# A lighter share of the attention's normalisation for GpSimd, and two dense steps ahead of the attention stage

## What was changed

In R, VectorE now adds the residual and applies the ReLU itself; GpSimd starts at the sum for the mean. GpSimd keeps centred values, deviations and reciprocals in two slots, and scales a pair after the next pair's centring and a gather, not before; VectorE's reciprocal moves behind the next pair's products, ScalarE's root behind its tanh, the store of a pair one pair later. Two of the 40 dense steps run alone ahead of R, and O3 has them in the pairs 1 to 8. The edge types are loaded when these two are stored. The functions of the dense steps are moved up unchanged.

```diff
@@ -45,12 +45,13 @@
 DW = DK * D
 
 
-DFIRST = {"O1": 0, "O2": 1 + PAIRS, "O3": 2 + 2 * PAIRS}
+EARLY = 2
+DFIRST = {"R": 0, "O1": EARLY, "O2": EARLY + 1 + PAIRS, "O3": EARLY + 2 + 2 * PAIRS}
 ZW = 4 + 2 * D
 SRC, DST = 4, 4 + D
 FIRST = 4
-DALONE = {"O1": 2, "O2": 2, "O3": 0}
-DWOVEN = range(1, 11)
+DALONE = {"R": EARLY, "O1": 2, "O2": 2, "O3": 0}
+DWOVEN = range(1, 11 - EARLY)
 DSTEPS = DFIRST["O3"] + DALONE["O3"] + len(DWOVEN)
 DSTRIDE = (N - 128 * DK) // (DSTEPS - 1)
 DSHIFT = N - 128 * DK - (DSTEPS - 1) * DSTRIDE
...
         sw = sb("sw", [128, PT])
+        sums_r = sb("sums_r", [128, PT, 16])
         lost = sb("lost", [128, 2, PT])
...
@@ -417,12 +419,17 @@
                     c = RING * r + j
                     if not last(c + 1):
                         load_types(c + 1)
-                    if not (isinstance(c, int) and c < 2):
-                        store_table("R", tab_r, c - 2, j, chunk(Z, c - 2, DST))
+                    if not (isinstance(c, int) and c < 3):
+                        store_table("R", tab_r, c - 3, 1 - j, chunk(Z, c - 3, DST))
+            dense_load(0)
+            for k in dense_alone("R"):
+                dense_load(k + 1)
+                dense_store(k)
+            sp.wait_ge(d_out, 16 * EARLY)
             load_types(0)
-            dense_load(0)
-            rounds(sp, r_round)
-            for c in (PAIRS - 2, PAIRS - 1):
+            for r in range(ROUNDS):
+                r_round(r)
+            for c in (PAIRS - 3, PAIRS - 2, PAIRS - 1):
                 store_table("R", tab_r, c, c % RING, chunk(Z, c, DST))
...
@@ -502,44 +509,49 @@
 
             def halves_sum(w, to):
 
-                nc.gpsimd.tensor_tensor(yc[:, PT:, 0:16], w[:, :, 0:16], w[:, :, 16:], ALU.add)
+                nc.gpsimd.tensor_tensor(w[:, :, 0:16], w[:, :, 0:16], w[:, :, 16:], ALU.add)
                 for n in (8, 4, 2):
                     pool.drain()
-                    nc.gpsimd.tensor_tensor(yc[:, PT:, 0:n], yc[:, PT:, 0:n], yc[:, PT:, n:2 * n], ALU.add)
+                    nc.gpsimd.tensor_tensor(w[:, :, 0:n], w[:, :, 0:n], w[:, :, n:2 * n], ALU.add)
                 pool.drain()
-                return nc.gpsimd.tensor_tensor(to[:, 0:PT].unsqueeze(2), yc[:, PT:, 0:1], yc[:, PT:, 1:2], ALU.add)
+                return nc.gpsimd.tensor_tensor(to.unsqueeze(2), w[:, :, 0:1], w[:, :, 1:2], ALU.add)
 
             def center_r(c):
 
-                w = y[:, PT * (c % 2):PT * (c % 2 + 1)]
+                e = slice(PT * (c % 2), PT * (c % 2 + 1))
                 pool.wait_ge(summed_r, c + 1)
-                nc.gpsimd.tensor_scalar(w, w, 0.0, None, ALU.max)
+                nc.gpsimd.tensor_tensor(sums_r[:, :, :], y[:, e, 0:16], y[:, e, 16:], ALU.add)
+                for n in (8, 4, 2):
+                    pool.drain()
+                    nc.gpsimd.tensor_tensor(sums_r[:, :, 0:n], sums_r[:, :, 0:n], sums_r[:, :, n:2 * n], ALU.add)
                 pool.drain()
-                nc.gpsimd.tensor_tensor(w, w, Z[:, c, :, DST:], ALU.add)
-                pool.drain()
-                halves_sum(w, ysum)
+                nc.gpsimd.tensor_tensor(ysum[:, 0:PT].unsqueeze(2), sums_r[:, :, 0:1], sums_r[:, :, 1:2], ALU.add)
                 pool.drain()
                 nc.gpsimd.tensor_scalar(ysum[:, 0:PT], ysum[:, 0:PT], 1.0 / D, None, ALU.mult)
                 pool.drain()
-                nc.gpsimd.tensor_tensor(yc[:, 0:PT], w, over(ysum[:, 0:PT]), ALU.subtract).then_inc(centered["R"], 1)
+                nc.gpsimd.tensor_tensor(yc[:, e], y[:, e], over(ysum[:, 0:PT]), ALU.subtract)
                 pool.drain()
-                nc.gpsimd.tensor_tensor(yc[:, PT:], yc[:, 0:PT], yc[:, 0:PT], ALU.mult)
+                nc.gpsimd.tensor_tensor(y[:, e], yc[:, e], yc[:, e], ALU.mult)
                 pool.drain()
-                halves_sum(yc[:, PT:], yvar).then_inc(var_set["R"], 1)
+                if c >= 2:
+                    pool.wait_ge(std_set["R"], c - 1)
+                halves_sum(y[:, e], yvar[:, e]).then_inc(var_set["R"], 1)
+                pool.drain()
 
             def scale_r(c):
+                e = slice(PT * (c % 2), PT * (c % 2 + 1))
                 pool.wait_ge(root_set, c + 1)
-                nc.gpsimd.tensor_tensor(Z[:, c, :, DST:], yc[:, 0:PT], over(yr[:, 0:PT]), ALU.mult).then_inc(stored["R"], 1)
+                nc.gpsimd.tensor_tensor(Z[:, c, :, DST:], yc[:, e], over(yr[:, e]), ALU.mult).then_inc(stored["R"], 1)
                 pool.drain()
 
             for c in range(AHEAD):
                 gather_r(c)
             for c in range(PAIRS - 1):
-                if c:
-                    scale_r(c - 1)
                 center_r(c)
                 if c + AHEAD < PAIRS:
                     gather_r(c + AHEAD)
+                if c:
+                    scale_r(c - 1)
             scale_r(PAIRS - 2)
...
+            dense_turned(0)
+            for k in dense_alone("R"):
+                dense_square1(k)
+                dense(k)
+            act.wait_ge(d_out, 16 * EARLY)
...
-            def deviation(c):
-
+            def deviation(c, slot):
+
+                e = slice(PT * slot, PT * (slot + 1))
                 hold(act, var_set["R"], c + 1)
-                nc.scalar.activation(ystd[:, 0:PT], yvar[:, 0:PT], ACT.Sqrt, bias=eps[:, 0:1], scale=1.0 / D).then_inc(std_set["R"], 1)
+                hold(act, root_set, c - 1)
+                nc.scalar.activation(ystd[:, e], yvar[:, e], ACT.Sqrt, bias=eps[:, 0:1], scale=1.0 / D).then_inc(std_set["R"], 1)
 
             def root_last():
-                act.wait_ge(centered["R"], PAIRS)
+                act.wait_ge(centered["R"], 1)
                 nc.scalar.activation(yq[:, 0:PT], yc[:, 0:PT], ACT.Square).then_inc(squared["R"], 1)
-                deviation(PAIRS - 1)
+                deviation(PAIRS - 1, 0)
 
             def r_round(r):
                 for j in range(RING):
@@ -698,38 +742,13 @@
                     if not last(c + 1):
                         hold(act, summed_r, c)
                         fetch_r(c + 1, (j + 1) % RING)
-                    if not (isinstance(c, int) and c == 0):
-                        deviation(c - 1)
                     if not last(c + 1):
                         squash(c + 1)
+                    if not (isinstance(c, int) and c == 0):
+                        deviation(c - 1, 1 - j)
             rounds(act, r_round)
             root_last()
...
+            for k in dense_alone("R"):
+                for part in (dense_first, dense_spread1, dense_norm1, dense_second, dense_spread2, dense_norm2):
+                    part(k)
+                settle()
...
             def invert(c):
 
                 if c >= 0:
+                    e = slice(PT * (c % 2), PT * (c % 2 + 1))
                     dve.wait_ge(std_set["R"], c + 1)
-                    v.reciprocal(yr[:, 0:PT], ystd[:, 0:PT]).then_inc(root_set, 1)
+                    if c >= 2:
+                        dve.wait_ge(stored["R"], c - 1)
+                    v.reciprocal(yr[:, e], ystd[:, e]).then_inc(root_set, 1)
 
             def norm_last(c):
 
@@ -1188,15 +1258,17 @@
                     v.tensor_tensor(ca[:, :, :], qs[:, :, CO - D:], over(att[:, 1], BASES), ALU.mult).then_inc(q_used, 1)
                     settle()
                     basis("R", c, j, BASES, xb_set_r, xb_used_r)
+                    invert(c - 2)
                     sum_in_blocks(c)
                     sum_over_blocks(c)
                     sum_out(c)
                     if c < PAIRS - 1:
+                        v.tensor_tensor(agg[:, :, :], agg[:, :, :], cur[:, j], ALU.add)
+                        settle()
                         if c >= 2:
-                            dve.wait_ge(centered["R"], c - 1)
-                        v.tensor_tensor(y[:, PT * j:PT * (j + 1)], agg[:, :, :], cur[:, j], ALU.add).then_inc(summed_r, 1)
+                            dve.wait_ge(var_set["R"], c - 1)
+                        v.scalar_tensor_tensor(y[:, PT * j:PT * (j + 1)], agg[:, :, :], 0.0, Z[:, c, :, DST:], ALU.max, ALU.add).then_inc(summed_r, 1)
                         dots(c + 1)
-                        invert(c - 1)
                         settle()
...
+            for k in dense_alone("R"):
+                dense(k)
+            pe.wait_ge(d_set, EARLY)
```

More of the change, by code:

```diff
@@ L646, in _, with dense_turned, dense_square1, dense @@
             rounds(act, b_round)
+            def dense_turned(k):
+                hold(act, d_turned, k + 1)
+                hold(act, d_prod, k)
+                copy(dxt[:, 0:512], bank[0][:, :])
+                copy(dxt[:, 512:], bank[1][:, 0:DW - 512]).then_inc(d_xt, 1)
+            def dense_square1(k):
+                hold(act, d_c1, k + 1)
+                nc.scalar.activation(dq, db, ACT.Square).then_inc(d_q1, 1)
+            def dense(k):
+                hold(act, d_v1, k + 1)
+                nc.scalar.activation(dstd[:, :], dvar[:, :], ACT.Sqrt, bias=eps[:, 1:2], scale=(1.0 + EPS) / D).then_inc(d_s1, 1)
```

(131 more changed lines are left out.)

## The program it belongs to

```python
x = _layernorm(x + _L0_gnn_ref(...))                       # graph convolution, batch norm, ReLU
x = _layernorm(x + _L1_gnn_ref(x, ..., etype))             # relational attention
x = _layernorm(x + _L2_gnn_ref(x, edge_index, ew))         # three propagation steps, clipped
x = _layernorm(x + _L3_gnn_ref(x, ...))                    # tensor product
...
# _L1_gnn_ref
x, y, c = h[src], h[dst], w_comp[etype]
msg = jnp.einsum('eb,ebo->eo', c, jnp.einsum('ei,bio->ebo', x, weight))
a = jnp.tanh(jax.nn.relu(jnp.sum((x @ A1_w.T + A1_b) * (y @ A2_w.T + A2_b + rel_emb[etype]), -1) / scale))
nei = jax.ops.segment_sum(a[:, None] * msg, dst, num_segments=N)
curr = h[src[last_e]] @ self_loop_weight
return jax.nn.relu(jnp.where((in_deg > 0)[:, None], nei + curr, 0.0))
```

## Where the time went without the edit

| | us |
|---|---|
| profiled execution | 2714.72 |
| its span | 2712.9 |
| VectorE, GpSimd, TensorE, ScalarE busy | 1721.0, 1892.9, 972.9, 458.0 |
| last row of B set by VectorE, first gather of R | 898.75, 902.3 |
| first and last instruction of VectorE in R | 936.44, 1379.6 |
| first gather of O1 | 1383.64 |
| VectorE in R, 1110 to 1175 (two pairs) | 53.56 busy of 65 |
| its first pair in R, 936.44 to 964.54 | 28.1 |
| the twelve pairs behind it, to 1345.85 | 381.3, 31.8 each |
| two dense steps alone, 1384.25 to 1409.34 | 25.1 |
| O3: a pair with a dense step on VectorE, 2097.63 to 2118.83 | 21.2 |
| O3: pairs without, 2160.89 to 2172.81 to 2184.36 | 11.9, 11.6 |
| first gather of H | 2200.15 |

### Its profile

One profiled execution on the slowest core, in us unless ns is written; L12 is line 12 of the kernel. 1 busy time (PEld: TensorE's weight loads), 2 busy tenths in 40 slices (PEclk: granted clock), 3 DMA queues, 4 the chain that ended last, 5 costly groups with the idle time before them and its releaser, 6 DMA issues.

```text
span 2712.9 us, 22266 instructions
## 1 busy us (share of the span) xinstructions
PE 972.9 (36%) x5713; PEld 686.6 (25%) x5713; DVE 1721.0 (63%) x3673; ACT 458.0 (17%) x931; POOL 1892.9 (70%) x2002
## 2 busy tenths in 40 slices
PE   0360000011138487777743333333022123433331
PEld 0360000011138354444422222222011112221221
DVE  3200000177759488888878887888788858877652
ACT  0120000000016233333311111111122101111100
POOL 6777777777741577777557776777677747777776
PEclk9985555555558688888855555555555556666665
DMA  5980000011102211111112222222222111111100
GB/s 110 193 288 13 2 2 2 8 15 14 15 5 34 61 28 42 36 36 36 25 39 65 65 65 60 65 60 56 41 52 65 43 18 19 22 19 19 18 13 11
DMA packets 216508, 120.68 MB, mean 44 GB/s; under 512 B 165684, under 2 KB 196002, under 8 KB 216417
## 3 DMA queue, kind: packets, MB, share of 16 engines
q1 hardware_dynamic: 154209, 95.91, 13.3%
q0 software_dynamic: 56448, 23.80, 6.1%
q10 hardware_dynamic: 5760, 0.02, 0.1%
HBM read 70.36 MB, written 52.04 MB: 45 GB/s over the span
## 4 chain that ended last, share of the span: by engine, by line
POOL 54%; issue 25%; DVE 9%; POOLq 6%; DVEq 2%; PE 1%; ACT 1%; DMA 1%; SPq 0%; ACTq 0%
POOL Z L454 26%; POOL P L454 14%; POOL aug L480 7%; POOL out L559 7%; POOLq L507 2%; DVEq L795 2%; PE bank L1442 1%; POOLq L519 1%; DVE ysum L1098 1%; POOLq L517 1%; DVE turned_ L922 1%; DVE yvar L1104 1%; POOLq L533 1%; DVE yc L1101 1%; POOLq L527 1%
## 5 line engine op out<-in xcount | busy, mean ns | idle before, releaser
L454 POOL DMA_INDIRECT P<-tab_o,i_safe x392 | 385.6, 984 | 147.2 <-issue 124.1
L454 POOL DMA_INDIRECT Z<-tab_b,i_ptr x196 | 199.5, 1018 | 139.9 <-DMA tab_b<-Z 78.1
L454 POOL DMA_INDIRECT Z<-tab_o,i_ptr x196 | 190.4, 972 | 89.1 <-issue 89.1
L454 POOL DMA_INDIRECT P<-tab_r,i_safe x196 | 193.0, 984 | 69.9 <-issue 61.1
L559 POOL DMA_INDIRECT out<-P,i_out x196 | 195.9, 999 | 59.7 <-issue 59.7
L1409 PE MATMUL banks<-wide 128*32 128x33 f32 x784 | 45.5, 244 | 533.4 <-DVE wide L1048 533.4
L454 POOL DMA_INDIRECT Z<-x,i_dst x196 | 187.2, 955 | 69.9 <-issue 63.6
L454 POOL DMA_INDIRECT Z<-aug,i_src x196 | 190.4, 971 | 63.1 <-issue 61.1
L480 POOL DMA_INDIRECT aug<-trow,i_aug x196 | 189.8, 969 | 61.1 <-issue 61.1
L1023 DVE TENSOR_TENSOR sw<-dinv,Z 128x14 f32<-128x14 f32 x14 | 2.8, 199 | 355.1 <-DMA Z<-aug,i_src 355.1
L1149 DVE TENSOR_REDUCE msg<-wide 128x64 f32<-128x1024 f32 (+1 forms) x196 | 191.5, 977 | 2.0
(11 more groups left out here) (286 smaller groups left out, 3166.6 us busy)
## 6 DMA issues: line engine op xcount, KB each, us to landing
aug<-wide SPq DMA_DIRECT2D x31, 450.0 KB
dx<-x SPq DMA_DIRECT2D x40, 320.0 KB, 3.2
out<-wide SPq DMA_DIRECT2D x40, 320.0 KB, 2.4
wide<-x SPq DMA_DIRECT2D x31, 400.0 KB
wide<-etype SPq DMA_DIRECT2D x13, 896.0 KB, 5.0
tab_o<-P SPq DMA_DIRECT2D x28, 224.0 KB, 2.1
P<-tab_o,i_safe POOLq DMA_INDIRECT x392, 2.4
tab_o<-Z SPq DMA_DIRECT2D x28, 224.0 KB, 3.3
```

What stands on the lines that cost most here:

```text
L454: nc.gpsimd.indirect_dma_start(to(t), None, table, bass.IndirectOffsetOnAxis(ap=index[:, c, t:t + 1], axis=0), bounds_check=limit, oob_is_ ...
```

## Timing with the edit

Change in run time: -1.2%.

The changed kernel takes 2683.15 us (median of 4 runs, 2682.38 to 2684.08) beside 2714.42 us of the kernel before (4 runs, 2710.47 to 2718.66): ratio 0.988, 95% interval 0.9868 to 0.9892, 31 us faster. The range forecast ended at 2695 us.

What follows compares the result with a forecast made beforehand. The prediction took GpSimd to bound the attention stage before and VectorE after, at 29.9 us a pair. It summed +2 us there and -12 us in O3 on 2715.8 to about 2707 us, range 2695 to 2721 us.

Steps and rivals of the forecast that it cites:

- That GpSimd was the bound, and what it would lose: Attention stage: GpSimd sets the pace at 32.5 us a pair; without two operations its loop falls to about 29.4 us.
- That VectorE would become the bound: Attention stage: VectorE's loop of 29.9 us, against GpSimd's 29.4 us, becomes the bound; a pair gains 1.9 us.
- That VectorE's loop would take 29.9 us a pair: Attention stage: first pair's 28.1 us, 0.75 us for the new step, about 2 us of TensorE waits, some GpSimd disturbance.
- The front: Ahead of attention: two dense steps make VectorE begin near 960 us, 24 us later; faster pairs give back about 22 us.
- The third propagation stage: O3: two fewer dense steps free 18.6 us on VectorE; about 12 us count, then the gathers bound.
- The way to a slower kernel: Attention: VectorE keeps to 31.2 us, TensorE at lower clock; stage 18 us later, kernel 2722 us; chance of slower 0.12.

## Review

### Why the prediction was wrong

The main cause of the measured 31 us: in the attention stage GpSimd held VectorE, since ScalarE takes the root of GpSimd's variance and VectorE waits for that root and for the tanh behind it. GpSimd's loop fell from 32.5 to 29.2 us a pair when VectorE took the ReLU and the residual's addition over, and ScalarE's waits for it shrank from 42.7 us in 11 pairs to 4.4 us in one. With the two operations simply left out of the kernel before, and nothing else touched, the attention stage lost 35.3 of its 480.5 us and the kernel took 2678.1 us beside 2715.2. In the changed kernel the attention stage gives 19 of the 31 us; the other 12 come from the third propagation stage, which has two dense steps less.

- **That GpSimd was the bound, and what it would lose: right.** Forecast was a loop of 29.4 us, measured 29.2 on average over eight rounds. The operations that stay became shorter too, at first: GpSimd's squaring of a pair took 1042 ns before and 934 ns in the first rounds after.
- **That VectorE would become the bound: right as far as the trace shows.** Until its last pair (4.4 us) neither TensorE nor ScalarE nor VectorE waits for GpSimd any more, and GpSimd waits for VectorE's sums in its last two rounds (2.5 and 5.9 us). But GpSimd's arithmetic still slows VectorE: with GpSimd's centring nearly left out, the stage was another 6.6 us shorter.
- **That VectorE's loop would take 29.9 us a pair: wrong, the step that failed.** In the changed kernel it went at 26.8 to 27.7 us for nine pairs and at 28.7 to 30.5 us for the last four. Over the twelve pairs behind the first that is 28.1 us on average (987.90 to 1325.14) instead of 29.9, or 21.6 us, and 2.1 us on the first (26.8 instead of 28.9). This is nearly the whole miss: VectorE's last pair starts 20.7 us earlier than before, where the forecast had it about 2 us later. With GpSimd's centring nearly left out, its pace was 27.6 us on average over the same twelve, with the new step in it.
- **Where the 29.9 us came from.** The prediction added to a first pair of 28.1 us 0.75 us for the new step, about 2 us of waits for TensorE and some disturbance by GpSimd's arithmetic. (The first three terms alone make 30.9, so the 29.9 us is not their sum.) The waits and the disturbance belong to a stretch in which VectorE was held at GpSimd's 32.5 us, and mostly go when it is not held: over four pairs the waits ahead of the products fell from 8.2 to 1.8 us. The new step measured 0.63 us. The kernel before came near the right figure in its first two pairs, 28.1 and 28.0 us, before ScalarE's first wait for GpSimd; the dense steps ahead of the old loop gave 28.0, 26.9, 27.9 and 26.7 us.
- **The front: VectorE's start was right, its price wrong.** Forecast near 960 us, measured 961.09, 24.7 us later, and all of it is in VectorE's own sum. But 24 us is not what the two dense steps cost, since an earlier VectorE does not keep its lead: GpSimd spends that time on its first gathers and waited only 13.7 us; with the dense steps moved alone the attention stage grew by 9.3 us (480.5 to 489.8), and with the new loop too (452.0 to 461.3). With the new loop and no dense steps ahead of it, VectorE started 29.1 us earlier than in the changed kernel and took 29.5 instead of 28.1 us a pair; no wait for GpSimd explains that, and what ties the two paces together there is open.
- **The third propagation stage: right.** Forecast -12 us, measured -11.7 (285.6 to 274.0), with VectorE then waiting 6.00 us for the last gather, as foreseen.
- **The way to a slower kernel** was a VectorE at 31.2 us a pair because of TensorE's lower clock. TensorE's clock was granted at 0.87 of full speed over four pairs of the changed kernel (1070.2 to 1180.5) instead of 0.82 (1119.9 to 1249.6 before), and VectorE's waits for it fell from 19.2 to 5.2 us in the stage.

The new order (scaling behind the gather, reciprocal behind the next products, root behind the tanh) brings little: with the lighter share in the old order the kernel had ratio 0.9892 (0.9876 to 0.9909) against 0.988 (0.9868 to 0.9892), and the attention stage took 463.1 instead of 461.3 us. The two halves of the change are unequal: the loop alone has ratio 0.9886, the dense steps alone 0.9987, since the 9.3 us that they cost ahead of the attention stage nearly use up the 12 us that they save at the end of the third propagation stage.

### What to carry to other kernels

Waits, slow instructions and clock spells of an engine, read while another engine holds it back, are not all its own: take its free pace from a stretch in which it runs ahead (here the first two pairs of the stage), and don't carry the rest into the sum. An engine whose idle time reads "issue" alone need not be the bound: look as well for who waits for it in every round, through other engines too (here ScalarE, 42.7 us before and 4.4 us after). While it is the bound, a microsecond off its loop counts once a round, and a delay counts only by what it makes that engine wait. When two engines' loops are as close as 27.5 and 29 us, work out both loops, and how far one may run ahead before it meets the other.

### What the runs showed of the hardware

**GpSimd's arithmetic slows VectorE's instructions with two inputs in SBUF and its small copies, not its reductions and not its products from PSUM.** The timeline of the kernel before, where both meet:

```profile
1119.64 1.15 POOL L526 TENSOR_TENSOR yc<-yc 128x448 f32<-128x448 f32 x1 [0.16 <-issue]
1119.92 1.35 DVE L1155 TENSOR_TENSOR msg<-wide 128x448 f32<-128x448 f32 x1
1120.93 0.86 POOL L505 TENSOR_TENSOR yc<-yc 128x224 f32<-128x224 f32 x1
1121.35 0.62 DVE L1157 TENSOR_REDUCE att<-msg 128x14 f32<-128x448 f32 x1
```

The product of two SBUF tensors takes 1.35 us instead of 0.62, the reduction right behind it its usual 0.62 us, and GpSimd's own two take 1.15 and 0.86 us instead of 0.93 and 0.66. The products with a PSUM input keep to 0.69 us before and after the change. Copies of 32x2 elements, with one input, are slowed too. In the kernel after:

```profile
1258.95 1.72 POOL L534 TENSOR_TENSOR y<-yc 128x448 f32<-128x448 f32 x1
1260.02 1.65 DVE L947 COPY blk<-turned_ 32x2 f32<-32x2 f32 x4
```

The four copies take 0.67 us at their shortest and 1.65 us here, and GpSimd's squaring 1.72 instead of 0.93 us (a two-input instruction of VectorE, 1258.86 to 1259.95, stood beside it as well). Over four pairs the 16 copies of this line took 5.8 us in the kernel before, 3.5 in the changed one (1070.2 to 1180.5) and 6.9 with the new loop but no dense steps ahead of it. The Trainium skill says in "GPSIMD Engine Reference", section "Specifications", that GpSimd's SBUF interfaces are shared with VectorE, with contention for instructions in a 2-port mode or with two SBUF inputs; the trace agrees for the two-input ones, and in which mode the copies ran it does not show. I had not expected how much depends on the phase: at 27.5 us a pair VectorE's sums mostly fell between GpSimd's operations for nine pairs, and from 1070.2 to 1180.5 us the two half-tile sums took 436 ns each instead of 710.

**A gap of GpSimd behind its scaling.** The operation behind the scaling of a pair starts 1.3 us late when gathers went before (1.31 us in the changed kernel, in every such round), and 0.17 us late in the kernel before in its last rounds, without gathers. That is over 4% of GpSimd's loop; no run here took it apart, so its cause stays open.
